# PV one unit behind the scores, fills behind the second score pair and emptied two units on

### Which function is being tuned?

```python
x = L0_attn_hidden_states
xn = _layernorm(x, axis=-1)
# s: attention of 32 heads
qkv = xn @ w_attn + b_attn
scores = einsum('bqhd,bkhd->bhqk', q, k) * SCALE
scores = where(causal, scores + slopes * rel, -inf)
attn = softmax(scores, axis=-1)
s = einsum('bhqk,bkhd->bqhd', attn, v).reshape(B, S, HIDDEN) @ w_proj + b_proj
# g: a gate with LoRA terms
g = silu(xn @ kernel + bias + lora_terms(xn))
x = x + s * g
```

### What does the change do?

On TensorE, the PV of a unit is issued one unit later: in an even unit behind the first score pair, in an odd unit at the old place behind the second. Fills are issued behind the second score pair rather than between the two, and the maxima of an even unit ahead of it. On ScalarE, a fill of unit n is emptied behind the first exponential of unit n + 2 rather than n + 1. The row of negated maxima (`neg`) is still emptied in unit 8, but behind the second exponential.

```diff
 FILL = {0: ("qk", 0), 2: ("qk", 1), 4: ("qk", 2), 6: ("qk", 3), 7: ("neg",), 8: ("v", 0), 10: ("v", 1)}
 WEIGHTS_AT = 2
-EMPTY = {n + 1: what for n, what in FILL.items()}
+NEG_OUT = 8
+EMPTY = {n + 2: what for n, what in FILL.items() if what[0] != "neg"}
...
+            def pv_before(trip, u, n):
+
+                if n:
+                    pv_part(trip, u, n - 1)
+                elif trip or u:
+                    pv_part(trip, (u - 1) % STEPS, NU - 1)
...
                     scores(0)
-                    if n % 2:
-                        maxes()
+                    if n % 2 == 0:
+                        pv_before(trip, u, n)
+                    maxes()
+                    scores(1)
                     fill(trip, u, n, plan, 0)
                     fill(trip, u, n, plan, 1)
-                    scores(1)
-                    if n % 2 == 0:
-                        maxes()
-                    pv_part(trip, u, n)
+                    if n % 2:
+                        pv_before(trip, u, n)
                     maxes()
                     fill(trip, u, n, plan, 2)
...
+            pv_part(DTS - 1, STEPS - 1, NU - 1)
             pe.wait_ge(s_exp, 2 + pairs.n)
...
-                if what == "neg" and plan.neg:
-                    neg_out(trip)
...
+            def empty_behind(trip, u, n, plan):
+
+                empty(trip, u, n, plan)
+                if n == 0 and (trip or u):
+                    empty(trip, (u - 1) % STEPS, NU, Plan((u - 1) % STEPS, trip == DTS - 1 and u > 0))
...
                         if pair == 0:
-                            empty(trip, u, n, plan)
+                            empty_behind(trip, u, n, plan)
+                        if pair == 1 and n == NEG_OUT and plan.neg:
+                            neg_out(trip)
```

### Where does the old version spend its time?

One profiled execution on the slowest core, in us unless ns is written; L12 is line 12 of the kernel. 1 busy time (PEld: TensorE's weight loads), 2 busy tenths in 40 slices (PEclk: granted clock), 3 DMA queues, 4 the chain that ended last, 5 costly groups with the idle time before them and its releaser, 6 DMA issues.

```text
span 748.5 us, 17556 instructions
## 1 busy us (share of the span) xinstructions
PE 661.0 (88%) x7385; PEld 329.9 (44%) x7385; DVE 547.3 (73%) x919; ACT 434.5 (58%) x582; POOL 118.7 (16%) x112
## 2 busy tenths in 40 slices
PE   2579999998999999999999999999999989783697
PEld 1256633334445454554545545454554524221243
DVE  6978066644777877778777777778778787874688
ACT  4662211117786868778676777778677766692000
POOL 2665000001010201101020010102000000032300
PEclk9799999998999999999999999999999999997699
DMA  9931311220111010111101011110101121365195
GB/s 281 283 103 41 81 61 43 102 85 15 48 36 54 24 53 27 56 48 31 66 10 54 35 50 46 31 54 23 53 28 42 47 77 44 79 124 131 35 357 209
DMA packets 48181, 57.43 MB, mean 77 GB/s; under 512 B 17504, under 2 KB 24360, under 8 KB 48104
## 3 DMA queue, kind: packets, MB, share of 16 engines
q1 hardware_dynamic: 45800, 52.12, 22.8%
q10 hardware_dynamic: 2304, 4.20, 1.5%
HBM read 29.09 MB, written 9.11 MB: 51 GB/s over the span
## 4 chain that ended last, share of the span: by engine, by line
PE 65%; DVE 13%; SPq 7%; DMA 7%; issue 4%; ACT 3%; POOL 0%; POOLq 0%; ACTq 0%; DVEq 0%
PE accp L787 14%; PE fillp L727 9%; PE fillp L689 8%; PE stp L764 7%; DVE tops L1284 7%; PE stp L846 6%; PE fillp L704 6%; PE stp L927 4%; DMA sc<-inv_d 3%; PE stp L771 2%; DMA bqk<-b_qk 2%; PE fillp L738 2%; PE stp L849 2%; PE stp L826 1%; DMA wv<-w_v 1%
## 5 line engine op out<-in xcount | busy, mean ns | idle before, releaser
L1284 DVE TENSOR_REDUCE tops<-fillp 128x4 f32<-128x512 f32 x576 | 371.8, 686 | 145.8 <-PE fillp L727 103.0
L1076 ACT ACTIVATE probs<-stp,exp_scale 128x1024 f32<-128x1024 f32 (+3 forms) x384 | 328.2, 898 | 68.4 <-PE stp L771 50.6
L787 PE MATMUL accp<-probs,va 128*32 128x512 f32 (+3 forms) x1536 | 165.3, 502 | 5.5 <-DVE raw L1320 5.5
L764 PE MATMUL stp<-qks 53*128 53x512 f16 (+3 forms) x768 | 129.1, 332 | 14.5 <-ACT probs L1076 12.6
L727 PE MATMUL fillp<-qks 51*128 51x512 f16 (+3 forms) x832 | 120.2, 315 | 8.4 <-DVE tops L1284 7.1
L689 PE MATMUL fillp<-xs,wqks 128*128 128x256 f16 (+1 forms) x696 | 98.6, 293 | 5.3 <-POOL wqks L1468 5.3
L764 PEld LDWEIGHTS stp<-qks 53*128 53x128 f16 x768 | 37.8, 93 | 107.4 <-ACT probs L1076 57.8
L689 PEld LDWEIGHTS fillp<-xs,wqks 128*128 128x128 f16 x696 | 65.1, 100 | 32.0 <-issue 12.8
L727 PEld LDWEIGHTS fillp<-qks 51*128 51x128 f16 x832 | 42.2, 93 | 74.7 <-DVE tops L1284 62.4
L771 PE MATMUL stp<-maskb,identb 64*128 64x128 bf16 x1024 | 71.5, 216 | 0.0
L1449 POOL CAST pieces<-qk 128x512 f16<-128x512 f32 x32 | 19.6, 611 | 242.5 <-ACT qk L980 242.5
(11 more groups left out here) (140 smaller groups left out, 490.1 us busy)
## 6 DMA issues: line engine op xcount, KB each, us to landing
qks<-pieces SPq DMA_DIRECT2D x192, 64.0 KB
probs<-in_L_attn_hidden_states SPq DMA_DIRECT2D x5, 1024.0 KB, 10.1
g_d<-probs ACTq DMA_DIRECT2D x16, 256.0 KB, 2.0
att<-raw SPq DMA_DIRECT2D x32, 128.0 KB
sc<-inv_d SPq DMA_DIRECT2D x8, 512.0 KB
out<-probs SPq DMA_DIRECT2D x12, 256.0 KB, 3.5
wqk<-w_qk SPq DMA_DIRECT2D x8, 256.0 KB, 2.8
va<-g_d SPq DMA_DIRECT2D x2, 1024.0 KB, 18.8
```

The source lines that it names most:

```text
L764: m = pe.matmul(stp[pairs.n % 2][:, j, 0:w], k_of(u, j, ROWS_ALL, pair, kb * P, (kb + 1) * P), q_of(u, j, ROWS_ALL, pair, (c + 1) * CH - w ...
L787: m = pe.matmul(accp[VC * h:VC * (h + 1), CH - w:CH], va[b][:, kb, g * HG + h, :], probs[(exps.n // 2 - 1) % 3][:, h, 0:w], start=(kb == 0 ...
L1076: act.activation(buf[:, 2 * pair:2 * pair + 2, 0:w], stp[i % 2][:, :, 0:w], ACT.Exp, scale=exp_scale[:, 0:1]).then_inc(s_exp, 1)
L1284: dve.tensor_reduce(tops[:, at:at + CT], bank[:, :].rearrange("p (s n) -> p s n", n=P), AX.X, ALU.max)\
```

### How fast was the old version?

| what | value |
|---|---|
| median of three runs | 750.82 us (747.35 to 751.74) |
| the profiled execution's own time | 750.36 us |
| its span | 748.5 us |
| TensorE matmul busy | 661.0 us (88%) |
| VectorE busy | 547.3 us (73%) |
| ScalarE busy | 434.5 us (58%) |
| GpSimd busy | 118.7 us (16%) |
| mean granted TensorE clock | 0.968 |

### Faster or slower?

Slower: a run takes 1.7% more time than it did.

The changed kernel took 762.89 us (median of four runs, 762.13 to 765.02) against 749.99 us for the kernel before (four runs, 747.35 to 751.74). The ratio is 1.0171, with a 95% interval of 1.0143 to 1.0199: it is slower by 1.7%. The profiled execution took 763.47 us, its span is 761.7 us.

What follows compares the result with a forecast made beforehand. The prediction took the matrix engine as the bound in the attention steps. Its sum was 751 + 16 - 6 = 761 us; it predicted 760 us, range 744 to 771 us, with 0.53 for slower by over 1%.

Steps and rivals of the forecast that it cites:

- The mechanism: Odd units of the attention steps: the second pair of maxima waits for the fill's bank, about 0.3 us, 16 us in all.
- the spread of the loss: Attention steps: about four fills a step, some 53 in all, each lose 0.3 us net, making 16 us.
- 1.88 us behind the scores: Odd unit of full width: the second pair of maxima starts this long behind the unit's first scores (415.22 to 417.10).
- The forecast's 2.14 us for the bank: Odd unit: bank free 2.14 us behind the scores (0.49 to exponential's start, 1.09 exponential, 0.56 emptying), plus a handoff.
- the forecast named 0.7 us: Units 3 and 11, with a narrow delayed PV: a longer wait of some 0.7 us, part already a wait for VectorE.
- The regain: Matrix engine, attention steps: 6 us back from 22 us of waits for exponentials, row-maximum reductions and the accumulator copy.
- The other side of the forecast: Attention steps: ScalarE no longer stalls for the fill, scores run further ahead, the bank comes free in time; 740 us.

### Why was the prediction right?

**The main cause.** The change empties a fill's PSUM bank behind the first exponential two units on. Of the pool's three banks the first pair of maxima in the odd unit takes the other two, so the second pair takes the fill's and has to wait for the emptying, on TensorE, which bounds the kernel. With nothing but the emptying put one exponential sooner, the changed kernel took 744.01 us rather than 762.89: the late emptying costs 18.9 us. All the rest of the change, with the emptying still one exponential later than in the kernel before, gives 6 us back against the 749.99 us before.

**The mechanism** forecast was this one, with 16 us lost, 6 us regained and 760 us for the time (its sum gave 761). The loss was 18.9 us and the regain 749.99 - 744.01 = 6.0 us; the time was 762.89 us. That the total came so near is in part luck, as the next three points show.

**The step that failed is the spread of the loss:** the forecast took a wait for the bank of 0.3 us net at about four fills a step, some 53 fills. In the changed kernel TensorE waits for the bank at two fills a step: 0.72 us in unit 3 (13 times, 9.4 us) and 0.40 us in unit 11 (14 times, 5.6 us), the two with a narrow PV ahead of the maxima. In full-width units almost nothing was lost. The forecast took the start of the maxima, 1.88 us behind the scores, from the kernel before. In the changed order, with the sooner emptying, they start 2.10 us behind (409.98 to 412.08 us, unit 5), and the bank, free about 2.07 us behind the scores, lets them start 2.12 us behind (421.65 to 423.77 us). The forecast's 2.14 us for the bank was near; the slack ahead of it in full-width units was undercounted. At the narrow PVs the forecast named 0.7 us, but its sum took 0.3 us net, which is less than either wait measured. The two errors nearly cancelled, by luck: 16 us in the sum, 15.0 us measured. That the full-width units stood at the edge was shown by emptying one exponential later: unit 5 then waited 1.18 us.

**A term that was left out:** TensorE's waits for exponentials were 10.1 us in the changed kernel and 6.2 us with the sooner emptying, a difference of 3.9 us. Most of it, 3.5 us, stands in three places where the exponential is queued behind the scaling of weights that wait for a DMA transfer. The kernel before has these waits too, and with the emptying one exponential later than in the change all waits for exponentials are only 5.7 us. So they don't grow with the hold on the bank, and how the emptying's place acts on them stays open.

**The regain** was of the right size, but the forecast derived its 6 us from no row, so this is luck as well. In the change the wait for the accumulator copy (5.5 us) and the V fill's wait for reductions (3.0 us) went away, and the maxima's waits for reductions grew by 9.0 us, from 7.1 to 16.1. With the sooner emptying, all waits of the matmuls for exponentials and for VectorE are 21.9 us against 26.0 us before. Of these 4.1 us, 3.4 us are waits for exponentials (9.6 to 6.2 us). TensorE's busy time is also 2.3 us less there (658.7 against 661.0 us); why is not shown.

**The other side of the forecast,** 740 us if the bank came free in time, is nearly what the kernel with the sooner emptying did, at 744.01 us.

**The lag of PV** is not what costs in the change: with the sooner emptying the lag is there in full, and the kernel is 6 us faster than before. But it can't be priced by itself. With that part alone the kernel took 784.75 us and with the late fills alone 819.54 us. Each alone leaves two pairs of maxima with only scores between them, and TensorE waits 56.1 and 61.1 us for VectorE's reductions; the late fills alone add 23.0 us of waits for the emptying.

### What carries over to other kernels?

In a pool of rotating banks, work out for every user when the bank that it takes comes free: start of the feeding matmul, what stands ahead of the emptying in its engine's queue, and the emptying itself. Moving an emptying past one exponential of about 1.1 us was worth 18.9 us one way and 82 us the other (the latter in one execution). Work it out in the new order and for the narrowest work between the two users, and don't judge a reordering by parts that only hold together.

### What did the runs show of the hardware?

Gaps on TensorE can cost more than their length. With the emptying put one exponential later, in the one execution of that kernel, busy time of matmuls was 688.1 us against 661.7 in the changed kernel, with the same 7385 instructions. From 420 to 540 us its mean granted clock was 0.91, where the changed kernel had 1.00. Three windows of that stretch, with columns start and end, length in us, busy time of PE, PEld, DVE, ACT and POOL, granted clock, DMA share and GB/s:

```profile
420.20:421.70 1.50, 0.00 (x0) 0.00 (x0) 0.33 (x1) 1.46 (x3) 0.00 (x0) 1.00 0.00 0
421.70:423.80 2.10, 1.78 (x27) 0.67 (x27) 1.53 (x3) 1.11 (x1) 1.76 (x2) 0.91 0.00 0
423.80:426.50 2.70, 2.70 (x16) 1.68 (x16) 1.55 (x3) 1.11 (x1) 0.00 (x0) 0.50 0.14 52
```

TensorE ran no matmul for 1.5 us, 1.78 us of the next 2.1 us, and then, with matmuls running throughout, the granted clock was 0.50, the level of 1.2 GHz. The fill there took 2.74 us where it takes 1.48 us in the changed kernel. The Trainium skill, page "TensorE: Matmul & The Clock Gate", section "What's actually happening", says that the throttled clock is the default and activity releases it; this stretch agrees, with 0.50 behind the gap and 0.91 over the 2 us that follow the last window. After the change itself, with gaps of at most 0.7 us for the bank, the mean granted clock was 0.964 against 0.968 before and TensorE's busy time the same within 1 us, so the clock is no part of its 13 us.
